# Last stage of a fused MoE and ternary FFN kernel: the output bias by two one-row matmuls on TensorE, the low part of the modulated rows on VectorE, GpSimd left with gathers alone

### What is the reference?

```python
# L1_cond: modulate and mix (b = 64 sequences, in_f = out_f = 64 rows seen as features)
w = scale * weight[:, :, :, 0] * y[:, None, :]
w = w * rsqrt(sum(w * w, axis=2, keepdims=True) + 1e-8)
x = einsum('boi,bil->bol', w, E)
# L1_ffn: ternary weights, 256 -> 1024 -> 256
h = relu(einsum('bsd,fd->bsf', x, Wq1) + b1)
out = einsum('bsf,df->bsd', h, Wq2) + b2        # b2 is c2 in the kernel
# around them
x1 = x + L0_ffn(L0_cond(x, cond))               # the residual
return x1 + L1_ffn(L1_cond(x1, cond))
```

### What was edited?

`add_c2` and its semaphore are gone. `x_one` writes into the ring `x1b` directly, `modulate` and `total` read it there, and the buffer `x1` is gone. `mod_lo` moves to VectorE, one tile later, between `x_one` and `mixed_lo`. The bias c2 is split once into two float16 rows (ScalarE and VectorE, in the expert stage), and each tile's down layer begins with two matmuls of one row, ones by c2, into the same accumulation.

```diff
@@ -177,7 +177,7 @@
 
         take = room(spare[:])
         zz, xr = take([P, RING, 2, D], F), take([P, RING, D], F)
-        x1 = take([P, 2, D], F)
+        c2_h = take([P, 2, D], H)
         take = room(work[:])
         xm_tok, xm = take([P, RING, 2, 2, P], H), take([P, 2, D], F)
         x1b = w_sb[:].bitcast(F).rearrange("p (t d) -> p t d", d=D)
@@ -221,9 +221,9 @@
             sem, ("sq_done", "ss_done", "nrm_sum", "root_done", "nrm_done", "nrm_out", "norm_in", "wt_hi",
                   "ones_done"))
         z_in, xr_in, o_out, xm_in = sems("z_in"), sems("xr_in"), sems("o_out", 2), sems("xm_in", XM)
-        (e_part, e_x1, e_x1b, e_xm, e_xmhi, e_xmlo, e_mix, e_zf, e_zhi, e_zlo,
+        (e_part, e_x1, c2_split, e_xm, e_xmhi, e_xmlo, e_mix, e_zf, e_zhi, e_zlo,
          e_up, e_relu, e_uhi, e_ulo, e_down, e_o) = map(sem, (
-             "e_part", "e_x1", "e_x1b", "e_xm", "e_xmhi", "e_xmlo", "e_mix", "e_zf",
+             "e_part", "e_x1", "c2_split", "e_xm", "e_xmhi", "e_xmlo", "e_mix", "e_zf",
              "e_zhi", "e_zlo", "e_up", "e_relu", "e_uhi", "e_ulo", "e_down", "e_o"))
 
 
@@ -453,22 +453,6 @@
                             in_offset=bass.IndirectOffsetOnAxis(ap=slot_of[1][:, k, t:t + 1], axis=0),
                         ).then_inc(z_in[t % RING], 16)
 
-                def add_c2(t):
-                    pool.wait_ge(e_x1, t + 1)
-                    if t == 0:
-                        pool.wait_ge(quant_done, 2)
-                    if t >= X1B:
-                        pool.wait_ge(e_o, t - X1B + 1)
-                    nc.gpsimd.tensor_tensor(x1b[:, t % X1B, :], x1[:, t % 2, :], c2_sb[:], ALU.add).then_inc(e_x1b, 1)
-
-                def mod_lo(t):
-                    pool.wait_ge(e_xmhi, t + 1)
-                    if t >= RING:
-                        pool.wait_ge(xm_in[(t - RING) % XM], 64 * turns((t - RING) % XM, t - RING + 1, XM))
-                    nc.gpsimd.tensor_tensor(xm_tok[:, t % RING, :, 1, :],
-                                            xm[:, t % 2, :].rearrange("p (q n) -> p q n", q=2),
-                                            xm_tok[:, t % RING, :, 0, :], ALU.subtract).then_inc(e_xmlo, 1)
-
                 for T in range(CT):
                     gather(T)
                 for u in range(RING):
@@ -486,15 +470,9 @@
                         gather(CT + s + RING)
                     if s + 4 in prep_step:
                         gather_z(prep_step[s + 4])
-                    if s in prep_step:
-                        add_c2(prep_step[s])
-                        mod_lo(prep_step[s])
                 for s in range(-2, NT):
                     if AHEAD <= s + AHEAD + 2 < NT and s + 2 >= 0:
                         gather_z(s + AHEAD + 2)
-                    if 0 <= s and s + AHEAD < NT:
-                        add_c2(s + AHEAD)
-                        mod_lo(s + AHEAD)
 
             @block.tensor
             def _(pe):
@@ -822,9 +800,12 @@
                         pe.wait_ge(e_o, t - 1)
                     if t == 0:
                         pe.wait_ge(y_done, TILES)
+                        pe.wait_ge(c2_split, 2)
                     o, tok = bank[4 + b][:, 0:D], slice(b * P, (b + 1) * P)
+                    for m in range(2):
+                        MM(o, ch[0:1, H_ONES:H_ONES + P], c2_h[0:1, m, :], start=(m == 0), stop=False)
                     for fc in range(FC):
-                        MM(o, u_hi[:, pr, fc, tok], V2_q[:, fc, :], start=(fc == 0), stop=False)
+                        MM(o, u_hi[:, pr, fc, tok], V2_q[:, fc, :], start=False, stop=False)
                         last = MM(o, u_lo[:, pr, fc, tok], V2_q[:, fc, :], start=False, stop=(fc == FC - 1))
                     last.then_inc(e_down, 1)
 
@@ -1035,6 +1016,9 @@
                         act.wait_ge(vf_in, 32)
                         nc.scalar.activation(hidden[:, 0:4096].bitcast(F), V_f[m], ACT.Abs,
                                              accum_out=asum[:, m:m + 1]).then_inc(abs_done, 1)
+                    if s == FT + 30:
+                        act.wait_ge(idx_ready, 1 + HALVES)
+                        nc.scalar.activation(c2_h[0:1, 0, :], c2_sb[0:1, :], ACT.Copy).then_inc(c2_split, 1)
                     if s in prep_step:
                         mod_hi(prep_step[s])
 
@@ -1539,17 +1523,26 @@
 
                 def x_one(t):
                     dve.wait_ge(e_part, t + 1)
-                    if t >= 2:
-                        dve.wait_ge(e_x1b, t - 1)
-                    STT(x1[:, t % 2, :], zz[:, t % RING, 1, :], gates[1][:, 1, t:t + 1], zz[:, t % RING, 0, :],
+                    if t == 0:
+                        dve.wait_ge(quant_done, 2)
+                    if t >= X1B:
+                        dve.wait_ge(e_o, t - X1B + 1)
+                    STT(x1b[:, t % X1B, :], zz[:, t % RING, 1, :], gates[1][:, 1, t:t + 1], zz[:, t % RING, 0, :],
                         ALU.mult, ALU.add).then_inc(e_x1, 1)
+
+                def mod_lo(t):
+                    dve.wait_ge(e_xmhi, t + 1)
+                    if t >= RING:
+                        dve.wait_ge(xm_in[(t - RING) % XM], 64 * turns((t - RING) % XM, t - RING + 1, XM))
+                    TT(xm_tok[:, t % RING, :, 1, :], xm[:, t % 2, :].rearrange("p (q n) -> p q n", q=2),
+                       xm_tok[:, t % RING, :, 0, :], ALU.subtract).then_inc(e_xmlo, 1)
 
                 def modulate(t):
                     dve.wait_ge(e_x1, t + 1)
                     if t >= 2:
                         dve.wait_ge(e_xmlo, t - 1)
                     TT(xm[:, t % 2, :].rearrange("p (q l) -> p q l", q=4),
-                       x1[:, t % 2, :].rearrange("p (q l) -> p q l", q=4),
+                       x1b[:, t % X1B, :].rearrange("p (q l) -> p q l", q=4),
                        modul[:, t, :].unsqueeze(2).to_broadcast([P, 4, SEQ]), ALU.mult).then_inc(e_xm, 1)
 
                 for s in range(HALVES * FT + 3):
@@ -1563,6 +1556,11 @@
                     route_dve(SHARED_BEATS + s)
                     if 0 <= s - FT - 6 < 8:
                         quantise(s - FT - 6)
+                    if s == FT + 31:
+                        dve.wait_ge(c2_split, 1)
+                        TT(c2_h[0:1, 1, :], c2_sb[0:1, :], c2_h[0:1, 0, :], ALU.subtract).then_inc(c2_split, 1)
+                    if s - 1 in prep_step:
+                        mod_lo(prep_step[s - 1])
                     if s in prep_step:
                         e_first(prep_step[s])
                         x_one(prep_step[s])
@@ -1596,7 +1594,7 @@
                 def total(t):
                     b = t % 2
                     dve.wait_ge(e_down, t + 1)
-                    dve.wait_ge(e_x1b, t + 1)
+                    dve.wait_ge(e_x1, t + 1)
                     if t >= 2:
                         dve.wait_ge(o_out[b], 16 * (t // 2))
                     TT(ob[:, b, :], bank[4 + b][:, 0:D], x1b[:, t % X1B, :], ALU.add).then_inc(e_o, 1)
@@ -1611,6 +1609,8 @@
                         hidden_lo(s - 3, 0)
                     if t < NT:
                         x_one(t)
+                    if AHEAD <= t - 1 < NT:
+                        mod_lo(t - 1)
                     if 0 <= s - 1 < NT:
                         mixed_lo(s - 1)
                     if t < NT:
```

### What does the profiler show before the change?

One profiled execution on the slowest core, in us unless ns is written; L12 is line 12 of the kernel. 1 busy time (PEld: TensorE's weight loads), 2 busy tenths in 40 slices (PEclk: granted clock), 3 DMA queues, 4 the chain that ended last, 5 costly groups with the idle time before them and its releaser, 6 DMA issues.

```text
span 811.6 us, 19369 instructions
## 1 busy us (share of the span) xinstructions
PE 724.9 (89%) x6270; PEld 535.9 (66%) x6270; DVE 549.5 (68%) x1096; ACT 405.0 (50%) x852; POOL 343.9 (42%) x346
## 2 busy tenths in 40 slices
PE   4877879999999999777999999999999778888998
PEld 2345567777776566455776777777777567676786
DVE  3684657767664676735787855686666678888854
ACT  5752255656554566324544334433333366666674
POOL 0000055555550774036652222244644467777500
PEclk9998899999999999979999999999999899999999
DMA  8710026566642447016552222555643334444311
GB/s 297 281 54 0 1 83 206 180 209 188 203 129 68 128 138 246 4 53 229 157 157 83 68 81 83 147 143 157 171 121 111 105 99 130 128 124 120 93 48 46
DMA packets 74651, 102.92 MB, mean 127 GB/s; under 512 B 12128, under 2 KB 60576, under 8 KB 73920
## 3 DMA queue, kind: packets, MB, share of 16 engines
q1 hardware_dynamic: 59968, 64.46, 24.7%
q0 software_dynamic: 13296, 36.32, 16.5%
q10 hardware_dynamic: 1296, 0.91, 0.4%
HBM read 69.47 MB, written 27.98 MB: 120 GB/s over the span
## 4 chain that ended last, share of the span: by engine, by line
PE 62%; DVE 13%; ACT 11%; issue 9%; DMA 3%; POOL 1%; SPq 0%; DVEq 0%; ACTq 0%; POOLq 0%
PE bank L655 6%; PE bank L657 5%; PE bank L656 5%; PE bank L671 5%; PE bank L689 5%; PE bank L691 5%; PE bank L690 5%; ACT W1f L1064 4%; PE bank L567 2%; PE bank L569 2%; PE bank L568 2%; DVE work L1551 2%; PE bank L580 2%; PE bank L634 2%; PE bank L581 2%
## 5 line engine op out<-in xcount | busy, mean ns | idle before, releaser
L424 POOL DMA_INDIRECT xg<-in_x,gather_cond x71 | 82.2, 1157 | 160.6 <-DVE gather_cond L1279 99.3
L424 POOL DMA_INDIRECT xg<-cond_out,gather_ffn x78 | 76.0, 975 | 166.3 <-PE bank L634 115.5
L956 ACT ACTIVATE hb_hi<-bank 128x512 f16<-128x512 f32 (+1 forms) x149 | 73.4, 492 | 83.3 <-PE bank L671 83.3
L1372 DVE TENSOR_TENSOR hs<-bank,xT_sb 128x512 f32<-128x512 f32 x78 | 53.9, 691 | 50.1 <-PE bank L657 46.5
L689 PE MATMUL bank<-W2f,hb_hi 128*128 x312 | 85.0, 273 | 0.2 <-DVE hb_lo L1381 0.2
L690 PE MATMUL bank<-W2f,hb_lo 128*128 x312 | 85.0, 273 | 0.0
L691 PE MATMUL bank<-W2f,hb_hi 128*128 x312 | 85.0, 273 | 0.0
L814 PE MATMUL bank<-W1f,hidden 128*128 128x256 f16 x256 | 62.0, 285 | 23.0 <-DVE W1f L1586 23.0
L435 POOL DMA_INDIRECT We<-cond_experts_out,slot_cond x64 | 65.5, 1023 | 38.6 <-DMA cond_experts_out<-yo 19.4
L671 PE MATMUL bank<-cf,hs 128*128 128x128 f32 x454 | 74.2, 273 | 6.1 <-DVE hb_lo L1381 4.8
L671 PEld LDWEIGHTS bank<-cf,hs 128*128 128x128 f32 x454 | 56.2, 141 | 23.7 <-DVE hs L1372 7.8
(11 more groups left out here) (235 smaller groups left out, 1976.7 us busy)
## 6 DMA issues: line engine op xcount, KB each, us to landing
ffn_experts_out<-yo SPq DMA_DIRECT2D x78, 128.0 KB, 1.9
cond_experts_out<-yo SPq DMA_DIRECT2D x71, 128.0 KB, 2.1
spare<-in_wexp SPq DMA_DIRECT2D x16, 512.0 KB, 4.3
W1f<-in_xT SPq DMA_DIRECT2D x8, 512.0 KB, 8.2
W1f<-in_wexp SPq DMA_DIRECT2D x8, 512.0 KB, 5.0
cond_out<-We SPq DMA_DIRECT2D x32, 128.0 KB, 2.0
We<-norms SPq DMA_DIRECT2D x8, 512.0 KB
spare<-in_x SPq DMA_DIRECT2D x32, 128.0 KB
```

The costliest lines, as they stand in the source:

```text
L424: pool.indirect_dma_start(out=to, out_offset=None, in_=src, in_offset=bass.IndirectOffsetOnAxis(ap=idx[:, t:t + 1], axis=0),).then_inc(x_i ...
L956: nc.scalar.activation(f2(hb_hi[:, T % 2, 0:n // P]), o[:, 0:n], how).then_inc(hhi_done, 1)
```

### How fast was the old version?

| | |
|---|---|
| time, median of 3 runs | 822.97 us (811.65 to 823.89) |
| profiled execution, its own time | 813.47 us |
| span of the profiled execution | 811.6 us |
| mean granted TensorE clock, of full speed | 0.975 |
| busy: PE / DVE / ACT / POOL | 724.9 / 549.5 / 405.0 / 343.9 us |
| busy from 700 to 750 us: PE / DVE / ACT / POOL | 42.52 / 44.07 / 31.83 / 37.56 us |

### Faster or slower?

New time over old: 0.9886, so faster.

The changed kernel takes 807.84 us (median of 20 runs, 802.85 to 813.3), the kernel before 816.27 us (median of 20 runs, 810.94 to 823.89). The ratio is 0.9886, with a 95% interval of 0.986 to 0.9911: 1.1% faster, which is 9.3 us of 816.27, with 7.3 to 11.4 us as the interval.

The account below looks back on a forecast made before the run. A ScalarE and VectorE loop bounds the last stage at 5.29 us a tile; shortened to about 4.4, TensorE binds at 4.75 to 4.9. Saving 10 to 14 us over 26 tiles, less 1 us tail: 11 us off, likeliest 810 us, range 796 to 821.

Parts of the forecast that it names:

- What bound the stage: Last stage: a loop of ScalarE and VectorE sets the period, 5.29 us a tile; TensorE is busy 25.75 of 30 us.
- The main cause: Last stage, VectorE: without GpSimd's two operations, L1586 falls by 0.54 us a tile and L1551 by about 0.5 us.
- A step that was too simple: GpSimd, last stage: busy 22.66 of 30 us, about a third each by the two operations it loses and the gathers.
- The price of the bias: TensorE, last stage: two one-row matmuls of 256 columns add 0.11 us each to 4.54 us a tile.
- my 4.75 us: Last stage: TensorE's time per tile with the bias matmuls, the new bound; 4.9 us with a bubble.
- The tail: End of the last stage, bound by TensorE: loses 1 us.
- The steady part: Last stage: the period falls by 0.4 to 0.55 us over 26 tiles, 10 to 14 us.
- The level: Whole launch: 11 us off, likeliest 810 us; measured times of before lie between 811.65 and 823.89 us.
- The feared other side: Last stage: gathers hold up VectorE, moved low part adds 0.2 to 0.4 us a tile, about 832 us; over 2% slower: 0.06.

### Why was the prediction right?

**What bound the stage: right.** I had read the period of the last stage, 5.28 us a tile, as a loop of ScalarE and VectorE, with TensorE idle for some 4 of 30 us. The timeline of the kernel before shows it: ScalarE ends the high part of the mixed rows, VectorE does the low part and then the modulation, ScalarE waits 1.91 us for that and only then turns to the next tile's ReLUs. TensorE waited for that low part (L1586) in turn, from 675 to 765 us before the change (total, times, longest):

```profile
PE bank L814 <- DVE W1f L1586: 12.5, 9, 2.1
```

In the changed kernel TensorE is busy 29.74 of 30 us and the period is 4.71 us.

**The main cause, shown.** In the kernel before, two operations of VectorE in that loop, the low part of the mixed rows and the modulation, took 969 and 945 ns, because the addition of c2 on GpSimd ran beside them; with the change they take 419 and 418 ns. That is 1.08 us out of the loop, enough to make TensorE the bound. With an addition and a subtraction put back on GpSimd that nobody reads or waits for, in the old order, both rose again, to about 805 ns, and the period to 5.06 us, 61% of the way. So it is contention; no hand-over or buffer is needed for it. The other 39% has not been brought back.

Who starts first matters: with the addition moved ahead of the gathers, the low part of the mixed rows, begun at 714.56, was not slowed (0.41 us) by the addition begun at 714.71, while the modulation, begun at 714.89, took 0.95 us. The Trainium skill, "SBUF — State Buffer", section "SBUF: two separate sides", states this: the port pair that VectorE and GpSimd share is "an exclusive lock, not a bandwidth split", and of a VectorE operation with two SBUF inputs and a GpSimd operation that reads SBUF, the one that starts first keeps it to its end. With the addition moved ahead, the trace agrees with that rule. In the kernel before, the recorded times do not fit it: the low part of the mixed rows began at 723.06, ahead of the addition's recorded 723.65, was slowed all the same, and ended at 724.04, while the addition was on record until 724.62. With the two unread operations it was the same (716.76, ahead of an addition recorded from 717.34).

**A step that was too simple, and wrong in part.** I charged the two slow operations to GpSimd's two operations together, and took both parts of the change as needed. They are not. I had also read GpSimd's time as a third each for the addition, the subtraction and the gathers; the gathers took 28.0 of 53.6 us, about half, and it is largely they that held the addition back. With only the bias moved to TensorE, and the low part of the modulated rows still 931 ns on GpSimd, the period was 4.71 us; with only that low part moved to VectorE, and the addition of c2 still on GpSimd, it was 4.80 us, and with the kernel before and nothing but the addition put ahead of the gathers, 4.80 us too, at 0.9899 of the time of before. What cost time before was the place: the subtraction waited 0.8 us a tile for ScalarE, the two gathers followed, and the addition stood behind them with 0.2 us idle ahead of it in 70 us, so the addition began 0.83 us after its input was there (722.82 to 723.65), beside both operations of the loop. Any of the three changes breaks that up. With two slow operations in the loop the period was 5.28 us, with one of them gone 4.80 us, so the first to go gave 0.48 us. The forecast did not suffer from the error, because either half of the change (4.71 or 4.80 us) comes to nearly the period of the whole (4.71 us); that was luck, and not foreseen.

**The price of the bias: sized too low in the sum, held by the margin.** I took two matmuls of 256 columns as 0.11 us each and allowed 0.15 us for a bubble on top. The pair costs 0.32 us (718.51 to 718.83 in the timeline; 4.71 less the 4.39 us measured without the pair): the second began about 0.12 us behind the first (the two are over at 718.90, and one takes 0.27), close to my price, and the rest, 0.10 us more than the usual pace, is the pause before the next matmul. TensorE's own work I had read as 4.54 us a tile from its busy time; it is 4.39. The two errors went opposite ways, and my 4.75 us met 4.71.

**The tail: sized too low.** I gave it 1 us, although my own 0.22 us a pair makes 2.2 us for ten tiles. From the last modulation to the end the stage went from 40.5 to 43.7 us, 3.2 us more; without the bias matmuls it was 40.5 again. Ten tiles still have their down layer to do there, and 10 times 0.32 is 3.2 us. The steady part gave more than I took, 15.8 us, so that the stage came to 12.6 us less.

**The level: partly luck.** The likeliest time, 810 us, is 11 us below 821, and the forecast did not say what level it started from. The three times known then had a median of 822.97 us, the profiled execution took 813.47, and 20 runs have 816.27. The launch gained 9.3 us where I took 11, and a start at 816.27 would have given about 805 us.

**The feared other side: did not come.** I had named the gathers as the possible true cause of the slow operations. In the changed kernel the low part of the mixed rows took between 414 and 425 ns in all 32 tiles, but it overlaps a gather in its first few instances only. The stronger evidence is the kernel with only the bias moved to TensorE: there the low part of the mixed rows began within a gather in nearly every steady tile (720.88, gather from 719.81 to 721.06) and took 425 ns on average.

**What stays open.** The stage gave 12.6 us in one pair of traces, the launch 9.3 us in the medians, with 11.4 us as the end of the interval. Why the last 39% of the period did not come back with the unread operations is open. The part ahead of the last stage scattered by 12 us between traces, and whether the change costs a few us there is not settled. Nor is who held the low part of the mixed rows between 723.06 and the recorded start of the addition, 723.65: the second gather was under way, but a VectorE operation with two SBUF inputs that began as far into a first gather (721.73, gather from 721.24) took its usual 0.69 us, and with only the bias moved to TensorE, the sum of the residual (`x_one`), also with two SBUF inputs, ran from 0.34 to 0.82 us into a second gather and took its usual 0.48 us. Both point to the addition, recorded late; this was not tried.

### What carries over to other kernels?

An elementwise operation on GpSimd has two prices: its own time, and what it does to the VectorE operation beside it, so look at which VectorE operation it overlaps, and whether that one is in the loop that sets the period. Try its place in GpSimd's order first: moving one line up gave 1.0% here (ratio 0.9899, interval 0.9865 to 0.9932), against 1.1% for the whole change. Once TensorE is the bound, a bias by matmul is not free: the pair of one-row matmuls cost 0.32 us a tile and 6.9 us of the last stage, and the kernel that leaves the bias out took 0.9744 of the time of before (0.9668 to 0.982).

### What did the runs show of the hardware?

One-row matmuls cost TensorE as much as full ones: the two, one row by 256 columns each, began about 0.12 us apart, where full 128-row matmuls of 256 columns start every 0.11 us. The next full matmul began about 0.20 us behind the second, so the pair took 0.32 us of the engine's time.

A VectorE operation with one input in PSUM was not slowed by GpSimd here. Before the change the normalisation (from PSUM) began at 720.49 beside a subtraction on GpSimd that ran from 720.16 to 721.10, and took 0.41 us, as it does in the changed kernel with no such neighbour (716.97); the first product of the next tile, all in SBUF, began at 720.82 and took 0.56 us instead of 0.48.

A faster loop uncovered a small new wait: VectorE's last sum waits for the store of an earlier tile's rows, up to 1.8 us in the steady part (four times, 4.2 us) and once 2.7 us near the end, at 802.50. In the steady part the tiles after it catch up (5.55, 4.19, 5.47, 4.19 and 4.55 us are 23.95 us, against 23.55 for five times 4.71), so it costs 0.4 us over those five tiles.
